# Two mixture-of-experts stages: from all tokens through every expert to blocks of 128 routed tokens

**Profile.** How to read it: one execution, slowest core, us unless ns; L and a number is a source line. 1 busy time by engine, 2 the same in 40 slices (tenths; PEclk the granted TensorE clock), 3 DMA queues, 4 the chain that set the end, 5 groups by cost and what they waited for, 6 DMA issues and landing times. The chain is left out here.

```text
span 2305.4 us, 42707 instructions
## 1 busy us (share of the span) xinstructions
PE 1750.2 (76%) x16463; PEld 993.8 (43%) x16463; DVE 1174.0 (51%) x2350; ACT 935.6 (41%) x1531; POOL 509.7 (22%) x358
## 2 busy tenths in 40 slices
PE   2772763899997269989995897158888888897498
PEld 1551542333434236643554465124444444444365
DVE  2673673888881333359443483635555554551322
ACT  1441442577773222211453253124555554553133
POOL 2112122000000000027442000013554554442000
PEclk8795885799998579989998798558999998999699
DMA  8414214222200211000000000131211221200010
GB/s 226 116 55 118 61 34 118 41 39 39 39 14 1 97 41 41 27 0 0 1 1 1 1 2 15 33 86 29 51 39 39 51 51 27 52 23 1 19 36 27
DMA packets 110672, 97.72 MB, mean 42 GB/s; under 512 B 20992, under 2 KB 94888, under 8 KB 109992
## 3 DMA queue, kind: packets, MB, share of 16 engines
q1 hardware_dynamic: 110504, 95.40, 16.1%
HBM read 52.87 MB, written 22.74 MB: 33 GB/s over the span
## 5 line engine op out<-in xcount | busy, mean ns | idle before, releaser
L1861 DVE TENSOR_REDUCE ta_mxp<-ps 128x1 f32<-128x401 f32 x512 | 264.4, 569 | 267.1 <-PE ps L1776 264.3
L2280 DVE TENSOR_REDUCE ac_mxp<-ps 128x2 f32<-128x802 f32 x256 | 239.7, 986 | 60.4 <-PE ps L2203 58.6
L2306 ACT ACTIVATE cT<-ps 128x512 f32<-128x512 f32 (+1 forms) x416 | 215.1, 604 | 90.3 <-PE ps L2219 77.4
L1884 ACT ACTIVATE ta_prob<-ps 128x2048 f32<-128x2048 f32 (+1 forms) x112 | 196.5, 1755 | 122.6 <-PE ps L1816 122.6
L2203 PE MATMUL ps<-kflat,ac_qb 48*128 48x401 bf16 x512 | 111.8, 360 | 52.7 <-DMA kflat<-kd 27.8
L1812 PE MATMUL ps<-qxf,ta_k 32*128 32x256 f32 (+1 forms) x1664 | 135.7, 410 | 11.4 <-ACT ta_shiftT L1902 9.2
L1776 PE MATMUL ps<-ta_kb,ta_qb 96*128 96x401 bf16 x512 | 131.1, 356 | 13.0 <-DMA ta_kb<-ta_kh 12.3
L2219 PE MATMUL ps<-ac_qb,kflat 50*128 50x256 bf16 x768 | 124.0, 281 | 12.2 <-ACT cT L2306 4.9
L2552 PE MATMUL ps<-xT,e_wi 128*128 128x512 f32 x256 | 116.2, 609 | 14.8 <-DMA e_wd<-in_e_down 10.3
L1948 POOL TENSOR_TENSOR yT<-ta_prob 128x1024 f32<-128x1024 f32 x40 | 94.1, 2352 | 141.7 <-ACT ta_prob L1884 122.1
L2562 PEld LDWEIGHTS ps<-e_wd,e_hid 128*128 128x128 f32 x1024 | 116.9, 192 | 7.7 <-issue 7.7
(11 more groups left out here) (325 smaller groups left out, 3401.9 us busy)
## 6 DMA issues: line engine op xcount, KB each, us to landing
ta_kb<-ta_kh SPq DMA_DIRECT2D x128, 100.1 KB
ta_kb<-ta_kl SPq DMA_DIRECT2D x64, 100.1 KB
kflat<-kd SPq DMA_DIRECT2D x32, 150.1 KB
v<-p_vt SPq DMA_DIRECT2D x16, 256.0 KB, 3.2
a_vs<-v SPq DMA_DIRECT2D x32, 128.0 KB, 2.6
e_wi<-in_e_in SPq DMA_DIRECT2D x8, 512.0 KB, 3.5
e_wd<-in_e_down SPq DMA_DIRECT2D x16, 256.0 KB, 3.6
kd<-c_part SPq DMA_DIRECT2D x36, 100.0 KB, 2.3
```

The source lines that it names most:

```text
L1861: v.tensor_reduce(mxp[:, qt * G + g, c:c + 1], k.ps[:, turns.bank(slot), 0:401], AX.X, ALU.max).then_inc(scores_read.s, 1)
L1884: a.activation(prob[0:rows, n % 3, :, 0:w], k.ps[0:rows, 2:6, 0:w], ACT.Exp, scale=scale).then_inc(exp_done.s, 1)
L2280: v.tensor_reduce(mxp[:, :, j // 4, j % 4], k.ps[:, 2 * (m % 2):2 * (m % 2) + 2, 0:401], AX.X, ALU.max).then_inc(scores_read.s, 1)
L2306: a.activation(prob[0:rows, slot(s, u), :], k.ps[0:rows, 4 + n % 3, :], ACT.Exp, scale=scale).then_inc(exp_done.s, 1)
```

**Starting point.**

| what | value |
|---|---|
| median time | 2300.92 us |
| the profiled execution's own time | 2307.22 us |
| its span in the trace | 2305.4 us |
| mean granted TensorE clock | 0.865 |
| TensorE matmul busy | 1750.2 us (76%) |
| VectorE busy | 1174.0 us (51%) |
| ScalarE busy | 935.6 us (41%) |
| GpSimd busy | 509.7 us (22%) |

**Reference program.**

```python
# first layer: top 2 of 8, gated by SiLU
pi = _sinkhorn(-logits)
_, top_idx = jax.lax.top_k(pi, TOP_K)
g = jnp.einsum('nd,efd->enf', xf, W_gate)
u = jnp.einsum('nd,efd->enf', xf, W_up)
y = jnp.einsum('enf,edf->end', jax.nn.silu(g) * u, W_down)
for k in range(TOP_K):
    out = out + y[top_idx[:, k], n_ar] * pi[:, k:k + 1]
...
# second layer: best 1 of 8, x in order of experts
for e in range(nE):
    h = _layernorm(xs, ln_g[e], ln_b[e])
    h = jax.nn.relu(h @ w1[e].T + b1[e])
    ye = xs + h @ w2[e].T + b2[e]
    y = y + jnp.where((es == e)[:, None], ye, 0.0)
out_sorted = alpha * y + (1.0 - alpha) * xs
```

**Patch.** Each token is computed only by the experts that it chose. `stage_route` counts the tokens of each expert with matmuls against ones and a triangle, gives each expert whole blocks of 128 places, and builds by one-hot matmuls, for each block, a column of token numbers to fetch, a column of result rows to write, and the expert's number. The number of blocks is fixed for the worst case: 23 for two experts per token, 15 for one. `stage_routed` walks the blocks: GpSimd fetches 128 token rows from a copy in DRAM by an indirect DMA, TensorE transposes them, VectorE copies the expert's input weights to a fixed place, TensorE, ScalarE and VectorE compute the hidden values and the result, and GpSimd writes it to DRAM rows by a second indirect DMA. At the end the results are read back in token order and added to `k.x` with their gains. Expert numbers are read into registers of TensorE and VectorE. The weights of all 8 experts are loaded into SBUF earlier, during the Sinkhorn iterations and during the last MLP. In the second stage the normed tokens are stored to DRAM and no longer transposed.

The diff, cut: the body of `stage_experts` goes altogether, and its lines are not repeated; prefix sums, constants, buffers and semaphore bookkeeping are left out.

```diff
-def stage_experts(nc, k, name, srcT, w_in, w_down, weight, gated):
...
+class Route:
+    def __init__(self, nc, ctx, name, top):
+        def sb(n, shape, dtype=F32):
+            return ctx.enter_context(nc.sbuf_tensor(name + "_" + n, shape, dtype))
+
+        self.top = top
+        self.groups = top * NT
+        self.blocks = (top * NT * P + E * (P - 1)) // P
+        self.hot = sb("hot", [P, self.groups, E])
+        self.gather = sb("gather", [P, self.blocks], U32)
+        self.scatter = sb("scatter", [P, self.blocks], U32)
+        self.expert = sb("expert", [P, self.blocks], U32)
+        self.results = nc.dram_tensor(name + "_results", ((top * NT + self.blocks) * P, C), F32, kind="Internal").ap()
+
...
+def stage_route(nc, k, name, way):
...
+    G, NB, R = way.groups, way.blocks, way.top
...
+            def chain(v):
+                n = [0]
+
+                def link(ins):
+
+                    n[0] += 1
+                    ins.then_inc(vec.s, 1)
+                    v.wait_ge(vec.s, vec.at(n[0]))
+
+                def groups(a):
...
+                link(v.tensor_copy(runs[0][:, PAD:, :], total))
...
+                link(v.tensor_tensor(rank[:, :, :], k.ps[:, 0, 0:G * E].rearrange("p (g e) -> p g e", e=E), off[:, :, :],
+                                     ALU.add))
+                link(v.tensor_tensor(rank[:, :, :], rank[:, :, :], way.hot[:, :, :], ALU.mult))
+                link(v.tensor_reduce(pos[:, :], rank[:, :, :], AX.X, ALU.add))
+                link(v.tensor_tensor(ahead[:, :, :], blocks(pos[:, :]), groups(steps[:, :]), ALU.subtract))
+                link(v.tensor_scalar(below[:, :, :], ahead[:, :, :], float(P), None, ALU.is_lt))
+                link(v.scalar_tensor_tensor(out=here[:, :, :], in0=ahead[:, :, :], scalar=0.0, in1=below[:, :, :],
+                                            op0=ALU.is_ge, op1=ALU.mult))
+                link(v.tensor_tensor(below[:, :, :], ahead[:, :, :], here[:, :, :], ALU.mult))
+                link(v.tensor_reduce(place[:, :], below[:, :, :], AX.X, ALU.add))
+                for r in range(R):
+                    some = slice(r * NT, (r + 1) * NT)
+                    link(v.tensor_tensor(rows[:, some, 0, :], here[:, some, :],
+                                         token[:, :].unsqueeze(2).broadcast_to([P, NT, NB]), ALU.mult))
+                link(v.tensor_tensor(value[:, :], target[:, :], pos[:, :], ALU.subtract))
+                link(v.tensor_tensor(rows[:, :, 1, :], here[:, :, :], blocks(value[:, :]), ALU.mult))
+                for h in range(2):
+                    some = slice(h * G // 2, (h + 1) * G // 2)
+                    link(v.tensor_tensor(spot[:, some, :], iota[:, :].unsqueeze(1).broadcast_to([P, G // 2, P]),
+                                         place[:, some].unsqueeze(2).broadcast_to([P, G // 2, P]), ALU.is_equal))
+                nv[0] = n[0]
+                link(v.tensor_tensor(passed[:, :, :], ends.unsqueeze(1).broadcast_to([P, NB, E]),
+                                     iota[:, 0:NB].unsqueeze(2).broadcast_to([P, NB, E]), ALU.is_le))
+                link(v.tensor_reduce(past[:, :], passed[:, :, :], AX.X, ALU.add))
+                link(v.tensor_scalar(way.expert[:, :], past[:, :], float(E - 1), None, ALU.min))
+                v.wait_ge(mm.s, mm.at(3))
+                link(v.tensor_copy(way.gather[:, :], k.ps[:, 2, 0:NB]))
+                link(v.tensor_tensor(way.scatter[:, :], k.ps[:, 2, NB:2 * NB], slots[:, :], ALU.add))
+                return n[0]
+
+            @block.vector
+            def _(v):
+                nv.append(chain(v))
+
+            @block.tensor
+            def _(pe):
+                flat = way.hot[:, :, :].rearrange("p g e -> p (g e)")
+                pe.matmul(k.ps[:, 1, 0:G * E], k.ones[:, :], flat, start=True, stop=True).then_inc(mm.s, 1)
+                pe.matmul(k.ps[:, 0, 0:G * E], k.keep_kq[:, :], flat, start=True, stop=True).then_inc(mm.s, 1)
+                for h in range(2):
+                    pe.wait_ge(vec.s, vec.at(nv[0] - 1 + h))
+                    for g in range(h * G // 2, (h + 1) * G // 2):
+                        ins = pe.matmul(k.ps[:, 2, 0:2 * NB], spot[:, g, :], rows[:, g, :, :].rearrange("p a n -> p (a n)"),
+                                        start=(g == 0), stop=(g == G - 1))
+                ins.then_inc(mm.s, 1)
...
+def stage_routed(nc, k, name, way, rows, wi, wd, gains, gated):
...
+    NB, G, R = way.blocks, way.groups, way.top
+    AHEAD = 8
...
+        y = sb("y", [P, NB, C])
+        xT = sb("xT", [P, 3, P])
+        w = sb("w", [P, 3, nw * F])
+        hid = sb("hid", [P, 2, FB * P])
+        gate = sb("gate", [P, 2, FB * P]) if gated else None
...
+        with nc.Block() as block:
+            @block.gpsimd
+            def _(g):
+                def gather(j):
+                    if j >= 4:
+                        g.wait_ge(gathered[j % 4].s, gathered[j % 4].at(16 * (j // 4)))
+                    g.indirect_dma_start(xg[:, j, :], None, rows, bass.IndirectOffsetOnAxis(way.gather[:, j:j + 1], 0)).then_inc(
+                        gathered[j % 4].s, 16)
+
+                def scatter(j):
+                    if j >= 4:
+                    g.wait_ge(out_read.s, out_read.at(j + 1))
+                    g.indirect_dma_start(way.results, bass.IndirectOffsetOnAxis(way.scatter[:, j:j + 1], 0), y[:, j, :],
+                                         None).then_inc(scattered[j % 4].s, 16)
+
+                for j in range(NB + AHEAD):
+                    if j < NB:
+                        gather(j)
+                    if j >= AHEAD:
+                        scatter(j - AHEAD)
+
             @block.sync
             def _(sp):
+                for n in range(4):
+                    sp.wait_ge(scattered[n].s, scattered[n].at(16 * len(range(n, NB, 4))))
+                for h in range(2):
+                    sp.dma_start(xg[:, h * HALF:(h + 1) * HALF, :],
+                                 way.results[h * HALF * P:(h + 1) * HALF * P, :].rearrange("(t p) c -> p t c", p=P)).then_inc(
+                                     back[h].s, 16)
 
             @block.tensor
             def _(pe):
+                at = [pe.value_load(way.expert[0:1, j:j + 1], min_val=0, max_val=E - 1) for j in range(NB)]
+
+                def transposed(j):
+                    pe.wait_ge(gathered[j % 4].s, gathered[j % 4].at(16 * (j // 4 + 1)))
+                    if j >= 2:
+                        pe.wait_ge(read.s, read.at(j - 1))
+                    pe.transpose(k.ps[:, j % 2, 0:P], xg[:, j, :], k.ident[:, :]).then_inc(mm.s, 1)
+
+                def hidden(j):
+                    pe.wait_ge(read.s, read.at(j + 1))
+                    if j >= 2:
+                        pe.wait_ge(vec.s, vec.at(j - 1))
+                    for n in range(nw):
                         for f in range(FB):
+                            ins = pe.matmul(k.ps[:, 2 + 2 * n + j % 2, f * P:(f + 1) * P],
+                                            w[:, j % 3, n * F + f * P:n * F + (f + 1) * P], xT[:, j % 3, :],
+                                            start=True, stop=True)
                         ins.then_inc(mm2.s, 1)
 
+                def down(j):
+                    pe.wait_ge(vec.s, vec.at(j + 1))
+                    if j >= 2:
+                        pe.wait_ge(out_read.s, out_read.at(j - 1))
+                    for f in range(FB):
+                        ins = pe.matmul(k.ps[:, 6 + j % 2, 0:C], hid[:, j % 2, f * P:(f + 1) * P],
+                                        wd[:, bass.ds(at[j] * (FB * C) + f * C, C)], start=(f == 0), stop=(f == FB - 1))
+                    ins.then_inc(st_ready.s, 1)
+
+                transposed(0)
+                transposed(1)
+                hidden(0)
+                for j in range(NB):
+                    if j + 2 < NB:
+                        transposed(j + 2)
+                    if j + 1 < NB:
+                        hidden(j + 1)
+                    down(j)
 
             @block.scalar
             def _(a):
+                def results(j):
+                    a.wait_ge(st_ready.s, st_ready.at(j + 1))
+                    a.activation(y[:, j, :], k.ps[:, 6 + j % 2, 0:C], ACT.Copy).then_inc(out_read.s, 1)
+
+                for j in range(NB):
+                    a.wait_ge(mm2.s, mm2.at(nw * j + 1))
+                    if gated:
+                        if j >= 2:
+                            a.wait_ge(vec.s, vec.at(j - 1))
+                        a.activation(gate[:, j % 2, :], k.ps[:, 2 + j % 2, :], ACT.Silu).then_inc(act.s, 1)
+                    else:
+                        if j >= 2:
+                            a.wait_ge(st_ready.s, st_ready.at(j - 1))
                         for f in range(FB):
+                            ins = a.activation(hid[:, j % 2, f * P:(f + 1) * P], k.ps[:, 2 + j % 2, f * P:(f + 1) * P],
+                                               ACT.Relu, bias=b1[:, j, f:f + 1])
```

(236 more changed lines are left out.)

18 lines of the change are left out of this document (removed), and 2 rows, old and new, of the table SECOND_HOME.

**Effect.** Run time went down by 5.2%.

The changed kernel takes 2185.94 us (median of four runs, 2184.61 to 2186.92) against 2304.4 us of the kernel before, run beside it. The ratio is 0.9483, with a 95% interval from 0.9454 to 0.9512: 118.5 us less. The profiled execution took 2185.76 us, its span is 2183.5 us.

What follows compares the result with a forecast made beforehand. TensorE was taken to bound both expert stages. They fall from 190 to 135 and 133 to 84 us; a dropped transposition gives 3 more: 107 us less, 12 given back for register loads. Forecast 2206 us, 8 in 10 between 2160 and 2250.

Steps and rivals of the forecast that it cites:

- Time per block: Expert stages' block loops: 3.7 and 2.9 us per block with handoffs and register addresses, so 85 and 44 us.
- Start and register loads: Start of both expert stages: filling the pipeline 8 us each, plus 12 us given back for unknown register loads.
- Routing and ends: Around the blocks: two routing stages about 20 and 15 us; last write, read-back and scaled additions 14 and 11 us.
- The weight loads hide under earlier stages.: Loading expert weights ahead of the expert stages: hidden under earlier stages, with no time added.
- Slower after all, at 2328 us: Each of 76 indirect DMAs holds GpSimd 3.6 us, 274 us serial; windows about 350 instead of 323 us; slower: chance 0.04.

**Why the prediction was right, and which terms were off.**

The main cause, outright: most of the expert work was computed for tokens that did not choose the expert, and it lay on the path, because TensorE bounded both stages. Blocks of chosen tokens cut the rows from 8192 in each stage to 2944 and 1920, padding included, and TensorE's busy time in the stretches around the two expert loops from 297 us to 98 us. With the weights resident but every expert on every token, the kernel took 2299.45 us, 0.9976 of the time before; with the blocks it took 2185.94 us, 0.9483.

The forecast was 2206 us, between 2160 and 2250; the time is 20 us below its middle. Term by term:

- *Time per block.* It was counted from the matmul records, 3.0 and 2.1 us, and then raised to 3.7 and 2.9 us for handoffs and register addresses. The raise was the mis-sized term: measured are 2.79 and 1.89 us. TensorE's queue has two transpositions and one block's hidden matmuls ahead of each down matmul, so that handoffs lie behind other matmuls. The profile's waits of TensorE within the first stage's blocks (us in total, times, longest) have one line:

```profile
engine line waited for: us in total, times, longest us
PE ps L2722 <- DVE e_xT L2780: 0.2, 1, 0.2
```

  In the second stage's blocks there are two waits, 1.0 us together. For all blocks 85 + 44 = 129 us were forecast; they took 66 us (870.6 to 936.4) and 32 us (2134.0 to 2166.0), 31 us less. That is more than 23 times 2.79 and 15 times 1.89 us (64 and 28), because TensorE starts each stage at the lower of its two clocks, having waited 17.2 and 12.1 us: the granted clock is 0.50 (1.2 GHz) from 870.5 to 872.5 us and from 2134 to 2138 us, and 1.00 (2.4 GHz) from 874.5 and 2140 us to the end of the blocks. With the experts' numbers fixed when the program is built, the pace was 2.79 us all the same: register addresses cost TensorE nothing. ScalarE's four evictions of a second-stage block, put close to 2.1 us, take 1.14 us, and the first stage's weight copy on VectorE 0.69 us where 0.81 us were taken; neither bounds a block.

- *Start and register loads.* Filling the pipeline was put at 8 us for each stage, with 12 us set aside for register loads, 28 us together; from the last fetch and write number that the routing makes (in the second stage from the expert stage's start) to the first hidden matmul it took 17.5 and 12 us. The size was right: without the 38 loads on each of the two engines the kernel took 2170.84 us, 15.1 us less. They stand at the head of TensorE's queue and of VectorE's, 0.67 us each, and hold the first block while its rows have landed.

- *Routing and ends.* Routing was put at 20 and 15 us; from the first matmul of the routing's counts to its last fetch or write number it took 18.8 us (834.3 to 853.1) and 12.0 us (2099.0 to 2111.0). The ends were put at 14 and 11 us; from the last down matmul to the last sum it was 12.3 and 8.3 us. Both were read from the right rows.

- *"The weight loads hide under earlier stages."* This step failed: the forecast put the loads at nothing. The transfers do hide; their issue does not. One issue behind 6.5 MB of queued transfers took 8.75 us, in a stage at whose end all engines meet, and the logits from which the first layer chooses its experts started 11 us later than before (15.5 us after the first issue, not 4.4). With the issues moved beside the Sinkhorn iterations the kernel took 2169.43 us, 16.5 us less.

- *Slower after all, at 2328 us.* The rival needed 3.6 us of GpSimd for each of 76 indirect transfers, one after another. A fetch holds GpSimd for 0.97 us and a write for 0.96 to 1.40 us; their landings overlap. In the first stage a pair only just fits into the 2.79 us of a block (0.97 + 1.21 us and two gaps of 0.30 us, without a longer pause from 892 to 917 us); in the second a pair takes 2.57 us against 1.89 us, and the 8 fetches issued ahead kept it off the path. With 8 more empty blocks in each stage the kernel took 2245.6 us, 59.7 us more: 47 us are block pace and register loads, and in the second stage the lead ran out, which cost 2.2 us of waits for rows and 1.5 us at the end.

Together: 31 us too many for the blocks and 8.6 us for routing and ends stood against 11 us of issue and 1.5 us at the starts that were left out, a net of about 27 us. The forecast was a step of 95 us; the spans of the two traced executions differ by 121.9 us, 27 us more, and the medians by 118.5 us. That the time came as close as 20 us is in part luck, since errors of opposite sign stood against each other.

**What to carry to other kernels.**

Where an engine is busy for nine tenths of a stage and most of its results are multiplied by zero, cutting those rows pays even after routing, fetching and writing back; price the fixed part (here 48 us around 67 us of blocks in the first stage) and the price of a block (here some 53 us within the two stages for 16 empty ones) beside what is dropped. Count a pipelined loop by its busiest engine without a surcharge if the order of issue keeps one block's handoffs behind the next block's work. Reading into registers where an engine would wait anyway should hide those loads, though no run here tried it. Issue large transfers from a queue whose stage does something else meanwhile: a transfer can be hidden while its issue is not.

**What the hardware showed that was not expected.**

An issue of a plain transfer, which takes 0.4 us where little is queued, took 8.75 us behind 6.5 MB (0.5 + 4 + 2 MB) of earlier ones in the same queue, and 8.34 and 8.38 us behind the same weights in two other builds. What held it, the traces do not show.

A register load from SBUF has a record of 0.30 us, but one follows the other after 0.67 us on TensorE's queue. The Trainium skill, page "DMA: Bandwidth & Descriptors", section "Latency and other measured facts", gives a floor of about 600 ns for `tensor_load`; the trace agrees, with 0.65 us per load in the second stage (14 steps in 9.1 us) and 0.67 us in the first (22 steps in 14.7 us).

An indirect write took GpSimd longer beside VectorE's weight copies. The timeline of the changed kernel near the end of the first stage, the last weight copy among it:

```profile
927.93 0.69 DVE L2776 COPY e_w<-e_wi 128x1024 f32 x1
...
928.05 1.40 POOL L2688 DMA_INDIRECT way_results<-e_y,way_scatter  x1 [1.39 <-ACT e_y L2750]
...
930.84 0.96 POOL L2688 DMA_INDIRECT way_results<-e_y,way_scatter  x1 [1.39 <-ACT e_y L2750]
```

It takes 1.40 us when it starts 0.12 us after the copy, and 0.96 us once there are no copies. The Trainium skill, page "SBUF — State Buffer", section "SBUF: two separate sides", says that a float32 copy from SBUF to SBUF on VectorE locks GpSimd out of a port pair that it needs to write descriptors. The trace agrees in direction, with 0.44 us more; it was not tested by itself here, and the 0.2 us of TensorE's waits within the blocks show no price of it.
